# Graph network kernel: paired 64-wide tiles in the node stages, the square on ScalarE, one store less

**Profile.** The page is one execution under the profiler, slowest core; times in us unless marked ns, Lnnn a source line. Parts: engine busy times, 40 slices in busy tenths (PEclk is TensorE's granted clock), DMA queues, the critical chain, the costliest instruction groups (busy, mean ns, idle before and its releaser), DMA issues. The chain is left out here.

```text
span 12051.7 us, 102675 instructions
## 1 busy us (share of the span) xinstructions
PE 4687.5 (39%) x20741; PEld 3092.3 (26%) x20741; DVE 7889.2 (65%) x18080; ACT 2695.3 (22%) x6163; POOL 7717.0 (64%) x8043
## 2 busy tenths in 40 slices
PE   7988851979997788771000000000000000000000
PEld 2445431865556555571000000000000000000000
DVE  8876646557773577687676767667666676655548
ACT  1433322222222222232111111111111111111331
POOL 6537760757772477506676767667676676767665
PEclk9988875559997899895555555555555555555555
DMA  3211124441114311262222222222222222333223
GB/s 93 86 47 43 27 21 119 91 88 27 26 26 100 70 25 25 48 168 60 49 52 49 52 49 52 47 49 52 49 52 49 49 51 53 78 89 104 68 82 121
DMA packets 913987, 748.41 MB, mean 62 GB/s; under 512 B 683659, under 2 KB 686860, under 8 KB 913612
## 3 DMA queue, kind: packets, MB, share of 16 engines
q1 hardware_dynamic: 652844, 486.95, 14.2%
q0 software_dynamic: 257152, 259.02, 12.8%
q10 hardware_dynamic: 3744, 0.19, 0.0%
HBM read 391.39 MB, written 354.17 MB: 62 GB/s over the span
## 5 line engine op out<-in xcount | busy, mean ns | idle before, releaser
L315 POOL DMA_INDIRECT round_g<-h_tab,round_ix x3920 | 3698.7, 944 | 1890.2 <-issue 1708.7
L2131 PE MATMUL round_pC<-round_sc,round_A 128*128 128x64 f32 x560 | 184.7, 426 | 4844.3 <-DVE round_sc L2203 4844.3
L1840 PE MATMUL conv_pU<-spl,conv_zT 128*128 128x320 f32 (+2 forms) x4704 | 1541.1, 457 | 52.1 <-DVE conv_cmb L1960 49.4
L2131 PEld LDWEIGHTS round_pC<-round_sc,round_A 128*128 128x128 f32 x560 | 140.2, 311 | 4888.9 <-issue 4888.9
L2200 DVE TENSOR_TENSOR round_msg<-round_g,round_pW 128x896 f32<-128x896 f32 x280 | 471.1, 1682 | 1055.4 <-DMA round_g<-h_tab,round_ix 1055.4
L1840 PEld LDWEIGHTS conv_pU<-spl,conv_zT 128*128 128x128 f32 (+2 forms) x4704 | 827.2, 196 | 463.3 <-issue 246.5
L1797 POOL DMA_INDIRECT mx_n<-conv_rows,conv_nx x784 | 766.6, 978 | 265.2 <-issue 237.4
L2145 ACT ACTIVATE round_pF<-round_same 128x896 f32<-128x896 f32 x281 | 259.1, 922 | 1848.0 <-DVE round_sc L2203 1836.4
L1790 POOL DMA_INDIRECT conv_g<-y_rows,conv_ix x392 | 393.3, 1003 | 407.8 <-DMA conv_ix<-src_d 267.4
L1884 ACT ACTIVATE conv_zT<-conv_pZ 128x256 f32<-128x256 f32 x784 | 299.2, 382 | 1449.7 <-PE conv_pZ L1830 1449.4
L429 POOL DMA_INDIRECT r_rows<-m_rr,pos_src x392 | 386.4, 986 | 333.9 <-ACT m_rr L595 213.6
(11 more groups left out here) (375 smaller groups left out, 14156.7 us busy)
## 6 DMA issues: line engine op xcount, KB each, us to landing
h_tab<-round_rows SPq DMA_DIRECT2D x280, 448.0 KB, 2.6
round_g<-h_tab,round_ix POOLq DMA_INDIRECT x3920, 2.6
mx_n<-bysrc_empty SPq DMA_DIRECT2D x56, 448.0 KB
n_conv_ga<-mx_n SPq DMA_DIRECT2D x56, 448.0 KB, 3.6
pair_sums<-sum_rows SPq DMA_DIRECT2D x28, 896.0 KB
sum_g<-r_rows SPq DMA_DIRECT2D x28, 462.0 KB, 3.9
x_rows<-n_net_o SPq DMA_DIRECT2D x28, 455.0 KB, 3.5
xd_rows<-bysrc_gx SPq DMA_DIRECT2D x28, 448.0 KB
```

The costliest lines, as they stand in the source:

```text
L315: pool.indirect_dma_start(out=dst[:, t, :], out_offset=None, in_=table, in_offset=bass.IndirectOffsetOnAxis(ap=idx[:, t:t + 1], axis=0)).t ...
L1840: x = t_.matmul(pU[par].rearrange("p j o -> p (j o)"), zT[par][0:w, k, :], splw[0:w, k, :], start=(k == 0), stop=(k == 2))
```

**Old kernel.**

- profiled execution: 12053.59 us, span 12051.7 us
- PE busy: 4687.5 us (39%) x20741
- DVE busy: 7889.2 us (65%) x18080
- ACT busy: 2695.3 us (22%) x6163
- POOL busy: 7717.0 us (64%) x8043
- DMA: 748.41 MB, mean 62 GB/s
- n_conv_pU (products of both node stages): per instruction, f32: L1485 65x64 median 315 ns, L1485 128x128 275 ns, L1504 65x64 275 ns
- n_conv_sq, the square of conv2 on DVE: L774 1.09 us each

**Computes.**

```python
# layer 0: message network, mean by source, node network
msg = relu(cat(x[dst], edge_attr_64) @ W1a + b1a) @ W1b + b1b
agg = segment_sum(msg, src) / max(count(src), 1)
x = layernorm(x + relu(cat(x, agg) @ W2a + b2a) @ W2b + b2b)
# layer 1: two spline convolutions (25 kernels of 64x64, four per edge), maximum by destination
def conv(h, W, root, b):
    m = einsum(basis, gather(h @ W)[src])
    return relu(where_empty_0(segment_max(m, dst)) + h @ root + b)
x1 = conv(x, W1, root1, b1); x2 = conv(x1, W2, root2, b2)
x = layernorm(x + cat(x, x1, x2) @ final_w + final_b)
# layer 2: ten rounds of a weighted sum by destination with a tanh-scaled norm, summed up
for l in 1..10:
    h = segment_sum(edge_weight * h[src], dst); h = h / (|h| + eps) * tanh(|h| + eps)
    z += w[l] * h
x = layernorm(x + z)
# layer 3: one sum over neighbours, scaled by degrees
x = layernorm(x + lightgcn(x, edge_index))
```

**Modification.** The 14 tiles of a block are cut into halves of 8 and 6 instead of 7 and 7. Where a tile is 64 wide (the input of `conv1`, the second turn of `net0` and `conv2`), two tiles side by side are turned at once as one 128 x 128 matrix, and multiplied at once by a 128 x 128 weight that holds the 64 x 64 weight twice on its diagonal. The first turn and product of `net0` and `conv2`, which are 128 wide already, stay single. The biases that were a 65th row of the weights become a product of a row of ones with a row of biases (`net0`, `conv2`); the bias of `conv1` moves into the edge stage and the fill of empty rows. The square of the layer norm in `net0` and `conv2` goes from VectorE to ScalarE. `conv2` stores its rows once (`x2_rows`) and no longer to `h_tab[0]` also; the first round gathers from `x2_rows`, for which the first pair of rounds is taken out of the GpSimd loop. The turned flags of `net0` get a PSUM tile of their own. The code of node stages without products, which nothing called, goes.

```diff
+NH = (8, 6)
+H0 = (0, 8)
...
+        twice = {n: sb(f"twice_{n}", [P, 2 * D]) for n in ("W2b", "root1", "F2")}
+        bias2 = {n: sb(f"bias_{n}", [1, NH[0], D]) for n in ("W2b", "F2")}
...
+                for k in range(2):
+                    for n, w in (("W2b", A["W2b"]), ("root1", A["root1"]), ("F2", A["final_w"][2 * D:3 * D, :])):
+                        ld(twice[n][k * D:(k + 1) * D, k * D:(k + 1) * D], w)
...
+                def two_of(tile, t):
+                    return tile[:, t:t + 2, :].rearrange("p a w -> p (a w)")
...
# first: turns of the inputs
-                                for t in range(T):
-                                    x = t_.transpose(pT[h][0:k1, t * P:(t + 1) * P], src[:, h * T + t, 0:k1], ident[:, :])
+                            if second:
+                                for t in range(NH[h]):
+                                    x = t_.transpose(pT[h][:, t * P:(t + 1) * P], buf["hb"][u][:, H0[h] + t, :], ident[:, :])
+                            else:
+                                for t in range(0, NH[h], 2):
+                                    x = t_.transpose(pT[h][:, t // 2 * P:(t // 2 + 1) * P], two_of(buf["xr"][u], H0[h] + t),
+                                                     ident[:, :])
...
# product1, conv1
+                                for t in range(0, NH[h], 2):
+                                    x = t_.matmul(two_of(pU[h], t), x1T[:, h, t // 2 * P:(t // 2 + 1) * P],
+                                                  twice["root1"][:, :], start=True, stop=True)
...
# columns2
-                                for t in range(T):
-                                    x = t_.transpose(pT2[:, t * P:(t + 1) * P], t2[h][:, t, :], ident[:, :])
+                            for t in range(0, NH[h], 2):
+                                x = t_.transpose(pT2[:, t // 2 * P:(t // 2 + 1) * P], two_of(t2[h], t), ident[:, :])
...
# product2
-                                for t in range(T):
-                                    x = t_.matmul(pU2[h][:, t, :], x2T[:, h, t * P:(t + 1) * P], w2[:, :],
-                                                  start=True, stop=True)
+                            t_.matmul(pU2[h][:, 0:NH[h], :].rearrange("p t n -> p (t n)"), ones_row[0:1, :],
+                                      bias2[n2][:, 0:NH[h], :].rearrange("a t n -> a (t n)"), start=True, stop=False)
+                            for t in range(0, NH[h], 2):
+                                x = t_.matmul(two_of(pU2[h], t), x2T[:, h, t // 2 * P:(t // 2 + 1) * P], twice[n2][:, :],
+                                              start=False, stop=(t == NH[h] - 2))
...
# ScalarE
+                        def squares(i, u):
+                            act.wait_ge(s_c, 2 * i + u + 1)
+                            a.activation(sq[:, :, :], y[u][:, :, :], ACT.Square).then_inc(s_sq, 1)
...
                                 for h in range(2):
                                     copy1(i, u, h)
                                     if not (isinstance(i, int) and i == 0 and u == 0 and h == 0):
                                         copy2(*before_h(i, u, h))
+                                    if h == 1 and not (isinstance(i, int) and i == 0 and u == 0):
+                                        squares(*before_b(i, u))
                                     hidden(i, u, h)
...
# VectorE: means, norm_start
-                            o.did(v.tensor_scalar(has[u][:, :, 0:T], cn.rearrange("p (h t) -> p h t", h=2), 1.0, None, ALU.min))
+                            for h in range(2):
+                                o.did(v.tensor_scalar(has[u][:, h, 0:NH[h]], cn[:, half(h)], 1.0, None, ALU.min))
...
-            o.did(v.tensor_tensor(sq, y, y, ALU.mult))
-            o.done()
-            o.did(v.tensor_reduce(st[:, 1, :], sq, AX.X, ALU.add))
+                            v.tensor_tensor(yy, yy, cols(st[:, 0, :], D), ALU.add).then_inc(s_c, 1)
+                            dve.wait_ge(s_sq, n + 1)
+                            o.did(v.tensor_reduce(st[:, 1, :], sq[:, :, :], AX.X, ALU.add))
...
-                  [("o", lambda b: blocks(h_tab[0][0:NP, :], TN)[b]), ("o", lambda b: blocks(x2_rows, TN)[b])], stream=True)
+                  [("o", lambda b: blocks(x2_rows, TN)[b])], stream=True)
...
-                                gather(pool, h_tab[half][:, :], at(ix[half], k), g[u], s_g[u])
-                        with pool.Fori(0, NL // 2 - 1) as pr:
+                                gather(pool, x2_rows[:, :] if first and half == 0 else h_tab[half][:, :], at(ix[half], k), g[u], s_g[u])
+                        body(0, first=True)
+                        with pool.Fori(1, NL // 2 - 1) as pr:
```

More of the change, by code:

```diff
@@ L258, in _ @@
                 sp.wait_ge(s_cp, 4)
-                for k in range(T):
+                for k in range(NH[0]):
                     sp.dma_start(net0_bias[k:k + 1, k, :], bv[:, :]).then_inc(s_bv, 16)
-                sp.wait_ge(s_bv, 16 * T)
+                sp.wait_ge(s_bv, 16 * NH[0])
             @block.gpsimd
@@ L276, in _ @@
                 o.did(v.memset(ones_row[:, :], 1.0))
-                o.did(v.memset(net0_bias[0:T, :, :], 0.0))
+                o.did(v.memset(net0_bias[0:NH[0], :, :], 0.0))
+                for n in twice:
+                    o.did(v.memset(twice[n][:, :], 0.0))
                 o.done()
@@ L390, in _ @@
                             sp.wait_ge(s_dig, 1)
-                            sp.dma_start(empty[1][:, :, :], A["sb2"].rearrange("(a b n) -> a b n", a=1, b=1)
-                                         .to_broadcast([P, TN, D])).then_inc(s_fill, 16)
-                            sp.wait_ge(s_fill, 16)
+                            for w in range(2):
+                                sp.dma_start(empty[w][:, :, :], A[f"sb{w + 1}"].rearrange("(a b n) -> a b n", a=1, b=1)
+                                             .to_broadcast([P, TN, D])).then_inc(s_fill, 16)
+                            sp.wait_ge(s_fill, 32)
                             for k in range(NU):
@@ L1327, in node_pass @@
         def node_pass(name, table, index, loads, into, stream=False):
-            mats = name in ("net0", "conv1", "conv2")
             second = name in ("net0", "conv2")
@@ L1363, in node_pass @@
                 mean = sb(f"n_{name}_mean", [P, 2, TN], F32, c)
-                k1 = 2 * D if name != "conv1" else D
                 n1 = 2 * D if name == "conv2" else D
[L1366 to L1378, removed]
@@ L1379, in node_pass @@
-                if second:
-                    x2T = sb(f"n_{name}_x2T", [D + 1, 2, T * P], F32, c)
-                    pT2 = ps(f"n_{name}_pT2", [D, 8 * P], F32, c)
+                if name == "net0":
+                    has = two("has", [P, 2, NH[0] + 1])
+                    hasT = sb(f"n_{name}_hasT", [NH[0] + 1, 2, P], F32, c)
+                    pH = ps(f"n_{name}_pH", [NH[0] + 1, P], F32, c)
+                if second:
+                    x1T = sb(f"n_{name}_x1T", [P, 2, NH[0] * P], F32, c)
+                    pT = [ps(f"n_{name}_pT", [P, 8 * P], F32, c)] * 2
+                    pU = [ps(f"n_{name}_pU", [P, 8, n1], F32, c)] * 2
+                    w1 = {"net0": Wcat, "conv2": R2F}[name]
+                    n2 = {"net0": "W2b", "conv2": "F2"}[name]
+                    t2 = [sb(f"n_{name}_t2_{h}", [P, NH[0], D], F32, c) for h in range(2)]
+                    x2T = sb(f"n_{name}_x2T", [P, 2, NH[0] // 2 * P], F32, c)
+                    pT2 = ps(f"n_{name}_pT2", [P, 4 * P], F32, c)
@@ L1382, in node_pass @@
                     pU2 = [ps(f"n_{name}_pU2_{h}", [P, 8, D], F32, c) for h in range(2)]
+                else:
+                    x1T = sb(f"n_{name}_x1T", [P, 2, NH[0] // 2 * P], F32, c)
+                    pT = [ps(f"n_{name}_pT{h}", [P, 4 * P], F32, c) for h in range(2)]
+                    pU = [ps(f"n_{name}_pU{h}", [P, 8, D], F32, c) for h in range(2)]
                 if name == "conv2":
-                    t1 = [sb(f"n_{name}_t1_{h}", [P, T, D], F32, c) for h in range(2)]
+                    t1 = [sb(f"n_{name}_t1_{h}", [P, NH[0], D], F32, c) for h in range(2)]
@@ new lines, in _, with copy1, hidden, copy2 @@
+                    @block.scalar
+                    def _(act):
+                        a = nc.scalar
+                        def copy1(i, u, h):
+                            n = 2 * (2 * i + u) + h
+                            act.wait_ge(s_T1, n + 1)
+                            ge(act, s_m1, n - 1)
+                            if name == "net0":
+                                a.activation(hasT[:, h, :], pH[:, :], ACT.Copy)
+                            w = (NH[h] if second else NH[h] // 2) * P
+                            a.activation(x1T[:, h, 0:w], pT[h][:, 0:w], ACT.Copy).then_inc(s_e1, 1)
+                        def hidden(i, u, h):
+                            n = 2 * (2 * i + u) + h
+                            act.wait_ge(s_m1 if name == "net0" else s_read1, n + 1)
```

(69 more changed lines are left out.)

241 lines of the change are left out of this document (80 added, 161 removed).

**Predicted.** conv1 was taken as bound by TensorE's products, conv2 by VectorE, net0 by a loop of VectorE, store and load. 12052.6 - 50 (conv1) - 20 (conv2) + 3 (net0) + 2 (setup) = 11988 us, range 11950 to 12022.

**After the run.** New time over old: 0.9965, so close to no change.

The changed kernel took 12014.0 us (median of 6, 12002.42 to 12019.39) against 12055.31 us of the kernel before (median of 6, 12049.31 to 12060.71): a ratio of 0.9965 with a 95% interval of 0.9952 to 0.9977, 41 us less. The profiled execution took 12019.17 us, its span 12017.4 us.

| span from the first to the last finished block, us | before | after | forecast change | measured |
|---|---|---|---|---|
| net0 (VectorE's product that ends the layer norm) | 527.4 | 542.9 | +3 | +15.5 |
| conv1 (ScalarE's ReLU that ends a block) | 227.5 | 180.0 | -50 | -47.5 |
| conv2 (as net0) | 366.6 | 375.7 | -20 | +9.1 |
| all between and behind | | | +2 | -11.4 |

What follows compares the result with a forecast made beforehand.

Steps and rivals of the forecast that it cites:

- all between and behind: Outside the three node stages: a few setup loads, +2 us; the rounds read other rows of the same size, 0.
- conv1, forecast 50 us less: conv1: 14 turns and 14 products per block become 7 and 7; block 6.7 us instead of 8.6, about 50 us less.
- the round trip of the transfers: conv1: what is left is store, load, turn, copy, product, add and ReLU over two buffers, DMA engines already 57% busy.
- The cost of a small f32 pass is nearly independent of its width: TensorE: 65x64 and 128x128 products both take 275 ns; halving passes should halve conv1's 7.4 us per block.
- net0, forecast 3 us more: net0: the square saves 0.1 us, the split `has` costs 0.2 us per block; +3 us expected.
- halved products bring nothing: net0: VectorE's 189.0 us wait for counts runs through VectorE, store and load, not TensorE; no gain from halving.
- within GpSimd's slack: net0: the square delays the next index load on ScalarE, but within GpSimd's slack; no separate size given.
- conv2, forecast 20 us less: conv2: held by VectorE (316.2 us busy); half of turn two and product two and one transfer go, 20 us expected.
- the short waits of VectorE and TensorE: conv2: VectorE waits 42.5 us for the first product, TensorE 90.2 us for inputs; the change shortens these waits.
- One transfer of five fewer in conv2: conv2: one of five transfers goes, helping to shorten the waits; part of the 20 us, no size of its own.
- The square on ScalarE at 0.1 us per block at most: conv2: VectorE waits 0.92 us plus handoff instead of its own 1.09 us square; at most 0.1 us per block gained.
- The way to the other side: net0's square drags index loads and gathers into the loop, +70 us; conv1 stays transfer-held; about 12080 us; chance of slower 0.03.

**Why the forecast held as a whole and failed in two of its three stages.**

The forecast was 11988 us (range 11950 to 12022), 64.6 us less; measured were 12014.0 us, 41 us less, at a ratio of 0.9965 (0.9952 to 0.9977). It was the pairing of two 64-wide tiles in the stage conv1 that made the kernel faster: with conv1 alone put back on single tiles the kernel took 12071.0 us, 57 us more, and the stage's span from its first to its last finished block went from 180.0 to 240.0 us. Times of stages below are such spans, each from one profiled execution.

- **conv1, forecast 50 us less, measured 47.5 us less (227.5 to 180.0 us).** This held in size and reason. VectorE had waited 206.8 us for the products in a stage of 250 us; with half as many turns and products TensorE's busy time between the first and the last block fell from 198.2 to 102.6 us, and a block went from 8.4 to 6.7 us. TensorE's granted clock also rose there, from 0.62 to 0.77 of 2.4 GHz, which the forecast had not counted on. What is left is in part the round trip of the transfers, as forecast: behind the start of the stage TensorE waited 57.9 us for its inputs, where it had waited 26.6 us.
- **"The cost of a small f32 pass is nearly independent of its width", so halving the passes halves the work: true of the pairs, but the sum had no term for the bias product.** The changed kernel adds the bias of the second product as one row of ones times one row of 512 or 384 biases; the diff showed it. In conv2 that took 57.6 us of TensorE's time, where the pairs took 31.4 us off the product and 21.4 us off the turn; in net0 it took 92.8 us, and the pairs took off 83.7 us. With it left out in both stages the kernel took 11990.3 us, 24 us less; net0 fell from 542.9 to 523.8 us, conv2 from 375.7 to 364.6 us. A one-row operand saves no time here: a pass of one row over 384 or 512 columns has a median of 587 ns in conv2, one of 128 rows over 128 columns 275 ns, and in the edge stages one of 128 rows over 320 columns 433 ns. The Trainium skill, in "TensorE: Matmul & The Clock Gate", section "LDWEIGHTS (loading the stationary operand)", says that a weight load takes its time by its columns and not by its rows; the trace agrees, with a median of 184 ns for the load of the single row of ones (1x128) and 192 ns for a full 128x128 weight (minimum, median, maximum):

```profile
L1500 PEld LDWEIGHTS n_conv_pU<-bias_F,ones_row x112: 181/184/328, 5040.3 to 5421.9; 1*128 1x128 f32 x112
...
L1503 PEld LDWEIGHTS n_conv_pU<-twice_F,n_conv_x2T x392: 186/192/333, 5041.3 to 5424.3; 128*128 128x128 f32 x196
```

- **net0, forecast 3 us more, measured 15.5 us more (527.4 to 542.9 us).** The loop through VectorE, the store and the load of the counts was read rightly, and "halved products bring nothing" held: with the pairs and without the bias product TensorE was busy 404.6 us instead of 487.7 us, and net0 took 523.8 us instead of 527.4 us. What failed is the missing term: TensorE, busy 488 of 528 us before, had little room, the bias product took more of it than the pairs gave back, and VectorE waited 38.9 us for second products where it had waited 11.4 us. The bias product is worth 19 us of net0, more than the whole loss. The forecast also said that the square on ScalarE delays the index loads "within GpSimd's slack". That slack was used up in part: between the first and the last block VectorE waited 62.9 us for gathered rows, and with the square back on VectorE 8.6 us. It cost little, as the wait for the counts fell in turn (125.0 against 182.8 us): with the square back on VectorE net0 took 536.6 us, about 4 us less than the profiles with it on ScalarE, which differ by as much among themselves, and the kernel 12012.2 us, level with the change.
- **conv2, forecast 20 us less, measured 9.1 us more (366.6 to 375.7 us).** The step that failed took the short waits of VectorE and TensorE as waits that less work for TensorE shortens. They are the end of a loop over two buffers: SyncE issues the loads of a block only behind the store of the block three before it, which waits for that block's layer norm; the loads land, then come the first turn and product, which the change leaves single, and VectorE's sums and layer norm, and the next store. In the kernel before, TensorE waited 53.4 us for such loads behind the start of the stage. Less work did not shorten the loop: with the pairs and without the bias product TensorE was busy 35 us less than before the change (281.4 to 246.3 us), and conv2 took 364.6 us, 2 us less. The order of issue did: with everything as changed but the loads issued ahead of that store conv2 took 331.8 us, 44 us less, and the kernel 11966.3 us. With that order and the second turn and product on single tiles it took 376.2 us, and with single tiles and the old order 374.7 us, so single tiles beside the bias product are held by TensorE itself (363 and 359 us busy), and the pairs are worth 44 us against them only once the loop is opened. The Trainium skill, "Perfetto Trace Analysis", section "Optimization Strategy", advises to find the gaps on the engine that matters, to see which semaphore ends them and to make that dependency start sooner or complete faster. The later store does that, and the trace bears it out, as VectorE's wait for the first product fell from 44.8 to 6.6 us (the start of the stage left out in both). Why the bias product, which lies in the loop only for the last half of each block, still costs 11 us of conv2 no run shows.
- **One transfer of five fewer in conv2 was counted as a help.** The DMA engines' share fell from 0.64 to 0.52 there and the stage did not get shorter, and at the later store's 331.8 us it was 0.58: nothing speaks for bandwidth as the limit. No run restored the second store alone.
- **The square on ScalarE at 0.1 us per block at most:** VectorE waits 1.01 us instead of working 1.09 us, as forecast.
- **The way to the other side does not add up as written.** 12052.6 + 70 for net0 - 20 for conv2 + 2 is 12105 us if conv1 gains nothing; 12080 us needs a conv1 that still gains 25 us. Neither half of it came: the square cost net0 about 4 us, not 70, and its transfers did not keep conv1 from gaining 47.5 us.

So net0 missed its forecast by 12.5 us and conv2 by 29 us. The bias product accounts for all of net0's miss and 11 us of conv2's; the other 18 us of conv2's are a gain of pairs that did not come while the loads stood behind the store. The stages between and behind were 11.4 us shorter in the profiled executions where 2 us more were forecast, which hid part of the miss. That is luck: without these 13.4 us the kernel would have taken about 12027 us, outside the range. No run tested them, and they stay open.

**What to carry to other kernels.**

Before counting on fewer instructions, cost every instruction that replaces them: one wide pass of a single row can eat what several small passes gave. Where two engines and a transfer share a loop, write the loop down from the timeline, from the store that waits for a result to the load behind it, and ask which of its links the change shortens; work that is off the loop is worth nothing until the loop is opened, and then it can be worth a lot. In a queue that is issued in program order, a store that waits for a late result belongs behind the loads that are already free to go (44 us of one stage here). And before calling a piece of work free because a run with more of it took the same time, ask what limits that run: two different limits can give the same length.

**What the runs showed that was not expected.**

- Costs on TensorE do not add up evenly. The four kernels of single or paired second products, with and without the bias product, took (the first of them is the kernel before, which also has the old halves and the square on VectorE):

| us | single, bias as a 65th row | single, bias product | pairs, no bias | pairs, bias product |
|---|---|---|---|---|
| net0 | 527.4 | 652.5 | 523.8 | 542.9 |
| conv2 | 366.6 | 374.7 | 364.6 | 375.7 |

In net0 the bias product costs 19 us beside pairs and 125 us beside single tiles, where TensorE is busy 637 of 652 us at a granted clock of 0.55. In conv2 it costs 8 to 11 us beside either.

- The granted clock moved with the order of issue alone: in conv2 it was 0.84 as changed and 0.99 with the later store, with the same instructions; TensorE's busy time fell from 305.8 to 264.6 us. How much of the 44 us comes from the clock and how much from the earlier loads these runs do not separate. A stretch can be less busy and have the higher clock (conv1: 198 of 228 us busy at 0.62, 103 of 180 us at 0.77).
- During a bias product of 512 columns (1.12 us in the changed conv2) TensorE's weight loads for the pairs stood idle for 0.76 us, and the eight passes of the four pairs then took 1.16 us:

```profile
5237.77 0.97 PEld L1503 LDWEIGHTS n_conv_pU<-twice_F,n_conv_x2T 128*128 128x128 f32 x8 [0.76 <-issue]
```

That idle time lies within the 1.12 us of the bias product, not behind it as had been expected, so it adds nothing to the price of the bias product. Leaving the bias product out gave conv2 11 us where 25 us had been expected.
